# A cross-attention block on one core: a new order of its setup, and another way to bring the first shift into the scores

### What does this kernel compute?

```python
# x: (32, 256, 256), context: (32, 77, 256), xa_mask: (32, 256, 77), all float32 but the mask
# H = 16 heads of D = 16; True in the mask takes a key away
xq  = layer_norm(x, qn_w, qn_b)
ctx = layer_norm(context, cn_w, cn_b)
q = (xq @ q_w).reshape(B, N, H, D)
kv = (ctx @ kv_w).reshape(B, M, 2, H, D)
k, v = kv[:, :, 0], kv[:, :, 1]
attn = jnp.einsum('bnhd,bmhd->bhnm', q, k) * scale
attn = softmax(jnp.where(xa_mask[:, None], neg, attn))
out = jnp.einsum('bhnm,bmhd->bnhd', attn, v).reshape(B, N, C) @ proj_w + proj_b
x = x + out
h = layer_norm(x, n2_w, n2_b)
return x + gelu(h @ fc1_w + fc1_b) @ fc2_w + fc2_b     # hidden size 1024
```

### What was edited?

The setup and the body of pair 0 are rewritten; from pair 1 on the bodies keep their order. For pair 0 the shift no longer goes through DRAM into `QM`: it is transposed on TensorE per half of the tokens, copied by ScalarE into a tile `first_shift`, and each score of pair 0 becomes two products into one bank, one of 125 rows (query, key, mask) and one with a constant tile `pick` that picks the head's row of the shift. The mask rows of pair 0 in `QM` are cast by GpSimd, in two halves by batch row, once the context is normalised; ScalarE writes `KM` and `KR`, takes over the high parts of xT and cT, stores k, and issues both gathers of k; SyncE gathers q in two halves. The first six maxima and their shift stand before the first scores (three more are issued on TensorE by then), and the transposes of pair 1 and the last three maxima stand among the scores. The weights' low parts of the MLP are spread over the setup and body 0, and loads are put in another order: the small vectors come as one array, the projection weight comes laid out by the host, and `x` leads on SyncE's queue.

```diff
+        FIRST_RB = (A[2], A[3], F[1])
+        FIRST_VP = A[0]
+        FIRST_SHT = F[0]
...
+        def max_half(bank, half, n):
+            return bank[:, 3 * half * MX:(3 * half + n) * MX].rearrange("p (h m) -> p h m", m=MX)
...
+        def gather_k_for_scores(eng, j, loaded):
             eng.wait_ge(s_mm, PB * j)
+            eng.wait_ge(k_hi_stored, K_STORES * (j + 1))
+            eng.wait_ge(k_lo_stored, K_STORES * (j + 1))
             for a, part in enumerate((0, 0, 1)):
                 eng.dma_start(KM[a:TAKEN:STEP].bitcast(F32).rearrange("p h b m -> p h (b m)"),
-                              kd[part].rearrange("(h d) n -> d h n", d=D)).then_inc(qm_loaded, 16)
+                              kd[part].rearrange("(h d) n -> d h n", d=D)).then_inc(loaded, 16)
...
         def spread_shift(eng, j):
-            eng.wait_ge(shiftT_done, j + 1)
+            eng.wait_ge(shiftT_done, j)
             eng.dma_start(sd, shiftT.bitcast(F32)).then_inc(shift_stored, 16)
-            eng.wait_ge(shift_stored, 16 * (j + 1))
...
+            def gather_q_for_scores(j, cols, loaded, first_half=None):
                 sp.wait_ge(s_mm, PB * j)
-                sp.wait_ge(mask_qk, MASK_PARTS * (j + 1))
+                sp.wait_ge(q_hi_stored, Q_STORES * (j + 1))
+                sp.wait_ge(q_lo_stored, Q_STORES * (j + 1))
+                sp.wait_ge(mask_qk, MASK_PARTS * (j + 1) if first_half is None else MASK_PARTS // 2)
                 for a, part in enumerate((0, 1, 0)):
-                    sp.dma_start(QM[a:TAKEN:STEP].bitcast(F32),
-                                 qd[part].rearrange("(h d) n -> d h n", d=D)).then_inc(qm_loaded, 16)
+                    sp.dma_start(QM[a:TAKEN:STEP, :, cols].bitcast(F32),
+                                 qd[part, :, cols].rearrange("(h d) n -> d h n", d=D)).then_inc(loaded, 16)
...
                 dst = out.rearrange("b (t p) c -> p (b t) c", p=P)
                 sp.dma_start(dst[:, bass.ds(j * TT + half * 2, 2), :], xin[par][:, 2 * half:2 * half + 2]).then_inc(y_stored, 16)
 
+            load_xa(0)
+            sp.dma_start(raw_q[:], q_w.rearrange("(k p) n -> p k n", p=P)).then_inc(q_w_loaded, 16)
             load_ctx(0)
-            load_xa(0)
-            for dst, src in ((raw_kv, kv_w), (raw_q, q_w)):
-                sp.dma_start(dst[:], src.rearrange("(k p) n -> p k n", p=P)).then_inc(qkv_loaded, 16)
             load_mask(0)
-            for dst, src in ((raw_w1, fc1_w), (raw_w2, fc2_w)):
-                sp.dma_start(dst[:], src.rearrange("(k p) n -> p k n", p=P)).then_inc(mlp_loaded, 16)
-            for qq in range(2):
-                for i in range(4):
-                    rows = slice(32 * i + 16 * qq, 32 * i + 16 * qq + 16)
-                    sp.dma_start(raw_p[rows], proj_w.rearrange("(q g i d) c -> q i d g c", q=2, g=G, i=4)[qq, i]).then_inc(pw_loaded, 16)
+            sp.dma_start(raw_w1[:], fc1_w.rearrange("(k p) n -> p k n", p=P)).then_inc(fc1_w_loaded, 16)
+            sp.dma_start(raw_w2[:], fc2_w.rearrange("(k p) n -> p k n", p=P)).then_inc(fc2_w_loaded, 16)
+            sp.dma_start(raw_p[:], proj_w).then_inc(pw_loaded, 16)
+            load_xa(1)
             load_ctx(1)
-            load_xa(1)
-            store_k(0)
-            store_q(0, 0)
-            store_q(0, 1)
-            gather_q_for_maxima(0)
-            gather_k_for_scores(sp, 0)
-            gather_q_for_scores(0)
+            store_q_high(0, 0)
+            store_q_high(0, 1)
+            store_q_low(0, 0)
+            store_q_low(0, 1)
+            gather_q_for_maxima(0, slice(0, TN), first_loaded)
+            gather_q_for_scores(0, slice(0, N), first_qm_loaded, True)
+            gather_q_for_scores(0, slice(N, TN), qm_loaded)
             load_mask(1)
             load_xin(0, 0)
...
+            def pick_rows():
+
+                pool.memset(first_shift[:].bitcast(F32), 0.0).then_inc(pick_done, 1)
+                pool.memset(pick[:].bitcast(F32), 0.0).then_inc(pick_done, 1)
+                pool.wait_ge(pick_done, 2)
+                pool.affine_select(out=pick[:, :, 0:M], in_=pick[:, :, 0:M].bitcast(F32),
+                                   compare_op=ALU.not_equal, fill=1.0, base=0,
+                                   pattern=[[-1, H], [0, M]], channel_multiplier=1).then_inc(pick_done, 1)
+                pool.affine_select(out=pick[:, :, M:MX], in_=pick[:, :, M:MX].bitcast(F32),
+                                   compare_op=ALU.not_equal, fill=-BIG, base=-H,
+                                   pattern=[[0, H], [0, 1]], channel_multiplier=1).then_inc(pick_done, 1)
+
+            def first_mask_for_scores(b):
+                pool.wait_ge(mask_loaded, 16)
+                toks = slice(b * N, (b + 1) * N)
+                for n in range(2):
+                    heads = slice(n * (H // 2), (n + 1) * (H // 2))
+                    pool.tensor_copy(QM[0:SHIFT, heads, toks], mask_u8[:, b].unsqueeze(1).to_broadcast([SHIFT, H // 2, N])).then_inc(mask_qk, 1)
...
             rstd_x(0)
+            pool.wait_ge(cn_done, NB)
+            first_mask_for_scores(0)
+            first_mask_for_scores(1)
             rstd_x(1)
             for n in range(4, 8):
...
+            def first_shift_rows(b):
+                if b == 0:
+                    act.wait_ge(pick_done, 1)
+                    act.wait_ge(first_shift_mm, 1)
+                else:
+                    act.wait_ge(shiftT_mm, 1)
+                act.activation(first_shift[0:H + 1, b * N:(b + 1) * N], FIRST_SHT[0:H + 1, b * N:(b + 1) * N],
+                               ACT.Copy).then_inc(first_shift_done, 1)
+
+            act.dma_start(vec_rows[:], vectors).then_inc(vecs_loaded, 16)
+            act.dma_start(raw_kv[:], kv_w.rearrange("(k p) n -> p k n", p=P)).then_inc(kv_w_loaded, 16)
+            act.wait_ge(consts, 12)
+            act.activation(warm[:], eps[:, 0:1], ACT.Exp)
             act.activation(KM[:].rearrange("p h b m -> p (h b) m"), pat_m[0:SROWS].to_broadcast([SROWS, H * NB, MX]),
                            ACT.Copy).then_inc(pat_done, 1)
+            act.activation(KR[:].rearrange("p h b m -> p (h b) m"), pat_r[0:RROWS].to_broadcast([RROWS, H * NB, MX]),
+                           ACT.Copy).then_inc(pat_done, 1)
+            act.wait_ge(vecs_done, 2)
+            weight_high(qw_hi, raw_q, q_w_loaded, 0, q_w_hi_done)
+            weight_high(kvw_hi, raw_kv, kv_w_loaded, 2, kv_w_hi_done)
             mask_for_maxima(0)
-            act.wait_ge(setup_done, 2 + 1)
+            for k in (1, 0):
+                act.wait_ge(xT_mm, KC - k)
+                act.activation(xT_hi[:, k], XT[k][:], ACT.Copy).then_inc(xT_hi_done, 1)
+            mlp_weight_high(0)
+            act.wait_ge(c_sum_done, 1)
+            act.activation(cT_hi[:], cT_cols, ACT.Copy).then_inc(cT_hi_done, 1)
+            load_rows()
+            act.wait_ge(q_bias_done, 1)
+            q_high(0, 0)
+            mlp_weight_high(1)
+            q_high(0, 1)
+            act.wait_ge(kv_bias_done, 1)
             k_high(0)
-            q_high(0, 0)
-            q_high(0, 1)
+            act.wait_ge(k_hi_done, G)
+            store_k_part(act, 0, k_hi, k_hi_stored)
+            proj_weight_high()
+            act.wait_ge(k_lo_done, G)
+            store_k_part(act, 1, k_lo, k_lo_stored)
+            mlp_weight_high(2)
             act.wait_ge(pat_done, 2)
...
-            for n in range(8):
+            gather_k_for_maxima(act, 0, first_loaded)
+            gather_k_for_scores(act, 0, first_qm_loaded)
+            mlp_weight_high(3)
+            for n in range(4, 8):
                 mlp_weight_high(n)
-            mask_for_scores(0)
-            shift_rows(0)
-            spread_shift(act, 0)
+            first_shift_rows(0)
 
             def body(j, par, mlp, prep, ahead):
...
+                    if not mlp and p == 3:
+                        first_shift_rows(1)
+                    if prep and p == (3 if mlp else 6):
                         k_high(j + 1)
-                    if prep and p == 5:
+                    if prep and p == (5 if mlp else 9):
                         q_high(j + 1, 0)
-                    if prep and p == 9:
+                    if prep and p == (9 if mlp else 11):
                         q_high(j + 1, 1)
                 high_o(j, 0, j + 2 if prep else j + 1)
...
+            def first_shifts(b, done):
+                ts = slice(b * TB, (b + 1) * TB)
+                dve.wait_ge(max_done, RBANKS // 2 * (b + 1))
+                dve.tensor_scalar(shift[:, H, ts], shift[:, 0, ts], GONE, None, ALU.is_gt).then_inc(done, 1)
+                dve.wait_ge(done, 1)
+                dve.tensor_scalar(shift[:, 0:H, ts], shift[:, 0:H, ts], FLOOR, -1.0, ALU.max, ALU.mult).then_inc(done, 1)
+
...
-                weight_low(kvw_lo[:, k], raw_kv[:, k], kvw_hi[:, k], 2, k, k + 1)
-            dve.wait_ge(bias_mm, 1)
-            dve.tensor_copy(bias[:, 0:2 * G], ST[1][:, 0:2 * G]).then_inc(setup_done, 1)
-            cT_split(0)
...
```

(284 more changed lines are left out.)

252 lines of the change are left out of this document (126 added, 126 removed).

### Where does the old version spend its time?

One profiled execution on the slowest core, in us unless ns is written; L12 is line 12 of the kernel. 1 busy time (PEld: TensorE's weight loads), 2 busy tenths in 40 slices (PEclk: granted clock), 3 DMA queues, 4 the chain that ended last, 5 costly groups with the idle time before them and its releaser, 6 DMA issues.

```text
span 790.5 us, 17109 instructions
## 1 busy us (share of the span) xinstructions
PE 753.7 (95%) x5615; PEld 635.8 (80%) x5615; DVE 602.0 (76%) x1379; ACT 522.3 (66%) x766; POOL 222.3 (28%) x202
## 2 busy tenths in 40 slices
PE   5749899999999999999999999999999999999998
PEld 5736779788887979788797978878797888879687
DVE  6737688788787888788787788878788887868453
ACT  4617666767666776776677676767767676667732
POOL 3322133240413324141322424042232405132130
PEclk8669899999999999999999999999999999999999
DMA  8464446344454444445544543544453454435100
GB/s 244 131 149 129 91 149 151 115 131 127 143 127 149 125 134 133 115 130 134 157 111 142 143 124 105 150 150 101 148 151 111 123 136 141 121 109 134 32 28 27
DMA packets 90918, 99.82 MB, mean 126 GB/s; under 512 B 11012, under 2 KB 65528, under 8 KB 90872
## 3 DMA queue, kind: packets, MB, share of 16 engines
q1 hardware_dynamic: 90134, 98.90, 45.1%
q10 hardware_dynamic: 754, 0.53, 0.4%
HBM read 68.57 MB, written 30.83 MB: 126 GB/s over the span
## 4 chain that ended last, share of the span: by engine, by line
PE 41%; issue 23%; DVE 12%; DMA 10%; POOL 7%; ACT 5%; SPq 1%; POOLq 1%; ACTq 0%; DVEq 0%
PE A L884 11%; PE F L884 10%; DMA xin<-in_x 5%; PE A L963 5%; PE ST L954 5%; DVE shift L684 3%; DMA QM<-sd 3%; POOL QR L435 2%; PE A L979 2%; DMA sd<-cT_lo 2%; DVE o_tok L732 2%; PE ST L936 2%; PE F L1008 2%; PE F L1010 2%; PE F L1009 2%
## 5 line engine op out<-in xcount | busy, mean ns | idle before, releaser
L528 ACT ACTIVATE probs<-ST 78x512 f32<-78x512 f32 x256 | 137.5, 588 | 62.1 <-PE ST L954 60.2
L1008 PE MATMUL F<-w_hi,g_hi 128*128 128x256 f32 x480 | 138.5, 289 | 0.0
L1010 PE MATMUL F<-w_hi,g_lo 128*128 128x256 f32 x480 | 133.8, 279 | 0.0
L1009 PE MATMUL F<-w_lo,g_hi 128*128 128x256 f32 x480 | 133.8, 279 | 0.0
L440 POOL TENSOR_TENSOR xin<-xin,projb 128x1024 f32<-128x1024 f32 x16 | 38.2, 2384 | 319.4 <-DVE g_lo L612 289.2
L548 ACT ACTIVATE QM<-mask_u 125x2048 fp32r<-125x2048 uint8 x64 | 116.9, 1898 | 0.0
L612 DVE TENSOR_TENSOR g_lo<-g_f,g_hi 128x512 fp32r<-128x512 f32 x128 | 88.3, 690 | 32.9 <-ACT g_hi L562 30.0
L954 PE MATMUL ST<-QM,KM 127*78 127x256 f32 x512 | 92.5, 294 | 6.2 <-DMA QM<-sd 3.2
L1008 PEld LDWEIGHTS F<-w_hi,g_hi 128*128 128x128 f32 x480 | 90.3, 188 | 6.2 <-issue 6.2
L954 PEld LDWEIGHTS ST<-QM,KM 127*78 127x78 f32 x512 | 59.1, 146 | 39.6 <-ACT probs L528 25.2
L1009 PEld LDWEIGHTS F<-w_lo,g_hi 128*128 128x128 f32 x480 | 90.5, 189 | 0.0
(11 more groups left out here) (171 smaller groups left out, 1859.8 us busy)
## 6 DMA issues: line engine op xcount, KB each, us to landing
QM<-qd SPq DMA_DIRECT2D x48, 512.0 KB, 6.4
xa<-in_x SPq DMA_DIRECT2D x16, 512.0 KB, 4.0
qd<-q_hi SPq DMA_DIRECT2D x32, 256.0 KB, 2.4
qd<-q_lo SPq DMA_DIRECT2D x32, 256.0 KB, 2.3
xin<-in_x SPq DMA_DIRECT2D x16, 512.0 KB, 5.4
QR<-qd SPq DMA_DIRECT2D x48, 160.0 KB, 2.7
out<-xin SPq DMA_DIRECT2D x30, 256.0 KB, 3.1
KM<-kd SPq DMA_DIRECT2D x48, 156.0 KB, 3.0
```

Of the source, the lines that this page charges most:

```text
L528: act.activation(probs[:, quad % NSLOT, 2 * (p % 2):2 * (p % 2) + 2], ST[p % 2][0:MX].rearrange("p (h n) -> p h n", n=N), ACT.Exp, scale=S ...
L1008: pe.matmul(dst, g_hi[:, k, tok], w2_hi[:, k], start=(k == 0), stop=False)
L1009: pe.matmul(dst, g_hi[:, k, tok], w2_lo[:, k], start=False, stop=False)
L1010: last = pe.matmul(dst, g_lo[:, k, tok], w2_hi[:, k], start=False, stop=(k == HC - 1))
```

### What were the times without the change?

| what | value |
|---|---|
| median of 3 runs | 791.77 us |
| profiled execution | 792.28 us, span 790.5 us |
| TensorE busy | 753.7 us (95%) |
| VectorE, ScalarE, GpSimd busy | 602.0, 522.3, 222.3 us |
| mean granted TensorE clock | 0.974 of full speed |
| TensorE busy in 0 to 10, 10 to 20, ... 60 to 70 us | 4.05, 7.56, 9.95, 5.97, 0.44, 9.53, 9.17 us |
| granted clock in the same stretches | 1.00, 0.69, 0.80, 0.54, 0.50, 0.76, 1.00 |

### Faster or slower?

New time over old: 0.9919, so faster.

The changed kernel takes 785.21 us in the median of 5 runs (784.24 to 785.84), beside 791.77 us before, also 5 runs: a ratio of 0.9919 with a 95% interval of 0.9900 to 0.9937, 6.6 us less. The profiled execution took 785.84 us with a span of 784.0 us, 6.5 us less than before.

A forecast was written before the change was run, and what follows sets the result against it. TensorE sets the time from pair 1 on; the change acts only on setup and pair 0. Some 15 us gained less 8 us given back makes 7 us, perhaps a microsecond or two more: 783.5 us, range 775 to 790.

The forecast's parts named there:

- What sets the start of pair 0: Setup: a chain of waits, ScalarE's mask cast before q's gather and the shift's DRAM trip, holds first scores until 55.18 us.
- two legs: Setup: q's gather waits for ScalarE's mask cast until 39.4 us; the shift's store through DRAM costs TensorE 8.40 us.
- The start of pair 0 at 39 to 41 us, some 15 us sooner: First scores of pair 0: 33.3 + 4 + 2 gives 39 to 41 us instead of 55.18.
- the maxima's start: Setup: maxima start no earlier than the 33.33 us of the kernel before; six take about half of 7.8 us.
- the 3.38 us ahead of it: Setup of the kernel before: 3.38 us spent on MLP weights before the maxima start at 33.33 us.
- A second product as dear as the first, 5.9 us: Pair 0's 32 scores took 5.9 us; a second product for each costs about as much again.
- 8 us given back in pair 0: Pair 0: doubled products, moved transposes and three maxima cost some 8 us, little of it hidden under ScalarE.
- half of 2.5 and 1.5 us: Pair 0: pair 1's transposes moved behind the first scores cost half of 2.5 us, three moved maxima about 1.5 us.
- the context's transposes: Pair 0: these also move behind the first scores and add to the loss, with no separate size given.
- A microsecond or two where the low clock ends sooner: Setup: its low clock ends sooner, perhaps gaining a microsecond or two more.

### Why was the prediction right, and where its steps were off?

The prediction said 783.5 us, between 775 and 790, and a gain at the start of pair 0 of which about half is given back inside pair 0. The kernel took 785.21 us. The way was right; several of its sizes were off, and that the sum comes within 2 us is in part luck, as they were off in both directions.

- **What sets the start of pair 0: right, and the main cause.** The prediction named two legs: the gather of q stood behind ScalarE's cast of the mask, and the shift's trip through DRAM stood behind that gather's transfers. The runs price them. With the early cast on GpSimd alone, put behind VectorE's splits, the kernel before fell from 791.11 to 787.06 us (ratio 0.9956). With all of the change but the cast put back on ScalarE, it took 791.87 us beside 790.90 before: no gain. With both, 784.68 us beside 791.11. So the main cause is the early cast, which lets the gather of q start at 34.47 us by itself and at 29.98 in the changed kernel, instead of 39.48. It is worth 4 us alone and about 7 in the new setup (791.87 against 784.68 to 785.21; the runs are from different chips, but their traces agree: pair 1 starts at 102.78 us without it and at 95.99 with it). The shift on the chip and the new order of the setup add the remaining 2.4 us, and only where the cast is early. No run takes these two apart. The trace shows what the shift's trip is worth at the start of pair 0: with the early cast alone the shift is ready on TensorE at 42.12 us and the first scores start at 50.87, 8.75 us later; in the changed kernel the shift's transposes start at 41.78 us and the scores at 42.78.
- **The start of pair 0 at 39 to 41 us, some 15 us sooner: too early in one execution, met in another.** The first scores came at 42.78 us, 12.4 us sooner than 55.18; in a second profiled execution of the same kernel they came at 40.85 us. The step that differs is the maxima's start, taken over from the kernel before at 33.3 us: it was 35.83 us, behind a wait of 6.25 us for the gather of k, and 33.44 us in the second. k is now projected behind q, its high part goes to DRAM at 24.42 us (23.75 in the second), and ScalarE issues the gather only at 28.80 us (27.08). The early gather of q seems to have a share in this, which the prediction did not count: with q's gather into `QM` under way the last part of k's gather, 9.8 KB, took 4.8 us to land (4.1 in the second); with the cast back on ScalarE, where that gather of q came only at 41.74 us, it took 2.1 us and the maxima started at 31.26. No run took the two transfers apart. The prediction also misread what set the old start. It put the 3.38 us ahead of it down to MLP weights, but the maxima wait in the program for the gather of q that is made for them (tile `QR`), whose last part was issued at 30.88 us and took 2.4 us to land. In the two runs that moved the cast alone it was issued 1.90 and 0.94 us later, and the maxima started 1.81 and 0.96 us later.
- **A second product as dear as the first, 5.9 us: too dear.** They cost 3.7 us at the end: 784.68 us with them and 781.00 without, on one chip. (On another chip the kernel without them took 785.60 us beside 790.90 before, and the changed kernel was not run there, so its price there is open.) The 5.9 us were the time that the scores' products cover, from the start of each group to the end of its last product. One product lasts 0.3 us, but the products overlap: at full clock, which these scores had (granted 1.00 from 55 us on), the next starts 0.12 us later, so 32 more in the same groups take 3.8 us.
- **8 us given back in pair 0: nearly right in sum, for partly other reasons.** The terms as the prediction named them, 5.9, half of 2.5 and 1.5 us, make 8.65 us even without the context's transposes. What was given back is 7.26 us, and that this is close is luck: the second products were put too high, and a term of 1.76 us was missing. From the first exponential to the end of the last it took 19.27 instead of 13.77 us, 5.50 more, with 5.10 us more of TensorE's work: the second products, the last three maxima, and the transposes of pair 1 that moved behind the first scores. Another 1.76 us went where the prediction had no term, between the last exponential and the MLP's transposes, in which TensorE's work is the same (10.21 and 10.23 us). The trace puts it on VectorE: pair 1's second q projection comes later, its low part ends at 60.58 us, and a split of the MLP weight (0.74 us) now stands ahead of pair 0's output, so that output starts 0.5 us before the last exponentials instead of 2.3. On TensorE it shows in the projection of this output, which waits for its low part from GpSimd, behind VectorE: 2.4 us in all instead of 0.7. No run took that split out, so this part is read from the trace only. The lines of VectorE and ScalarE in the kernel after, and then before:

```profile
59.83 0.75 DVE L775 SCALAR_TENSOR_TENSOR q_lo<-F,bias,q_hi 128x512 fp32r<-128x512 f32 x1 [0.24 <-ACT q_hi L587]
60.50 0.74 DVE L863 SCALAR_TENSOR_TENSOR w_lo<-raw_w,vecs,w_hi 128x512 fp32r<-128x512 f32 x1
61.16 1.31 DVE L805 STREAM_TRANSPOSE o_tok<-A 128x512 f32<-128x512 f32 x2
...
61.68 1.07 ACT L598 ACTIVATE probs<-ST 78x512 f32<-78x512 f32 x2 [0.92 <-PE ST L1129]
```

```profile
65.45 0.75 DVE L669 SCALAR_TENSOR_TENSOR q_lo<-F,bias,q_hi 128x512 fp32r<-128x512 f32 x1 [0.97 <-ACT q_hi L517]
66.12 1.30 DVE L698 STREAM_TRANSPOSE o_tok<-A 128x512 f32<-128x512 f32 x2
...
68.40 1.07 ACT L528 ACTIVATE probs<-ST 78x512 f32<-78x512 f32 x2 [0.80 <-PE ST L954]
```

- **A microsecond or two where the low clock ends sooner: right in size, in another place, and by luck.** The prediction put it in the setup. It is in pair 0's MLP: TensorE stands for 1.70 us before the transposes, and behind that the granted clock is at the lower of its two levels (0.50, that is 1.2 of 2.4 GHz) from 82 to past 88 us before, but only to about 81 us after, where the same work starts at 77.80. That stretch took 5.90 us instead of 7.33. Why the clock came back sooner is not settled, and this gain is not shown to be the change's: the same stretch took 6.14 us in the second execution of the changed kernel, and 7.20 and 6.08 us in the two runs of the kernel before that moved the cast alone. Without the second products it took 4.64 and 4.65 us, with the granted clock at 1.00 all along.

```profile
82.00:84.00 2.00, 1.24 (x6) 1.24 (x7) 0.70 (x2) 0.09 (x1) 1.10 (x1) 0.51 0.91 253
84.00:86.00 2.00, 2.00 (x11) 2.00 (x10) 1.30 (x2) 1.73 (x3) 0.00 (x0) 0.50 1.03 226
86.00:88.00 2.00, 2.00 (x12) 2.00 (x11) 0.41 (x2) 0.86 (x2) 0.00 (x0) 0.50 1.06 217
88.00:90.00 2.00, 2.00 (x10) 1.62 (x10) 0.80 (x2) 0.00 (x0) 0.00 (x0) 0.78 0.64 122
```

These are stretches of two microseconds of the kernel before (busy time of TensorE, its weight loads, VectorE, ScalarE, GpSimd; granted clock; share of the DMA engines; GB/s); those of the kernel after are:

```profile
78.00:80.00 2.00, 2.00 (x11) 2.00 (x11) 0.42 (x1) 0.80 (x2) 0.14 (x1) 0.50 1.07 270
80.00:82.00 2.00, 2.00 (x16) 2.00 (x16) 1.11 (x3) 1.88 (x3) 0.00 (x0) 0.85 1.07 234
82.00:84.00 2.00, 2.00 (x13) 1.68 (x12) 1.09 (x3) 0.30 (x1) 0.00 (x0) 1.00 0.93 202
```

### What carries over to other kernels?

Where two waits stand on one path, price each alone and both together: here the early cast alone gave 4.05 us, the rest alone nothing, and both 6.4 us, since the second leg shows only when the first is gone. Count what a shortcut adds to the busiest engine behind it as carefully as the wait that it takes away: 12.2 us of lead became 6.4, and 5.5 of what was lost went in pair 0's scores, which got 5.1 us more of TensorE's work. And when work is moved to an idle engine, look at what the others do beside it, and at which transfers now run at the same time: the same cast on GpSimd was worth 1.4 us beside VectorE's weight splits and 4.05 us behind them.

### What did the runs show of the hardware?

GpSimd's cast and some of VectorE's instructions hold each other up. In the kernel before with GpSimd's casts put right behind the normalising, two splits of the q weight took 3.16 us instead of 0.87 and the four casts 10.21 us instead of 7.40. The first of the four casts took 4.31 us, and VectorE normalised x and split the kv weight from 11.03 to 13.73 us beside it, at full speed:

```profile
11.18 4.31 POOL L464 CAST QM<-mask_u 125x2048 fp32r<-125x2048 uint8 x1 [0.83 <-DVE cn L638]
...
11.03 1.38 DVE L644 TENSOR_SCALAR xa<-xa,moms,rstd 128x256 f32<-128x256 f32 x4
12.32 1.41 DVE L760 SCALAR_TENSOR_TENSOR kvw_lo<-raw_kv,vecs,kvw_hi 128x512 fp32r<-128x512 f32 x2
```

With the casts started behind VectorE's last split of xT it was a product with a scalar (2.09 us for two instead of 0.42) and a copy of 125x2496 elements (2.60 us instead of 1.45) that were held. VectorE's instructions that read a PSUM bank ran at their usual time beside the casts in all of these runs (the low part of xT took 0.69 us). The changed kernel has only such instructions beside its casts, and there the four take 7.40 us.

The Trainium skill, GPSIMD Engine Reference, section 8 "Key points", says that GpSimd shares its SBUF interfaces with VectorE and contends with VectorE instructions that have two SBUF inputs or run in a 2-port mode. This case's traces agree for the split of the q weight, with two SBUF inputs (3.16 instead of 0.87 us); beside the split of the kv weight, which has two as well, it was the cast that was held (4.31 us, where the casts of the changed kernel take 1.89 each). The product with a scalar and the copy read one tensor each; whether they ran in a 2-port mode no run here shows.
